# First query chunk and expert chunks in two transfers each, and tanh ahead of casts, in a two-layer attention and expert kernel

## The diff under test

The first query chunk arrives in two transfers of 512 columns with a semaphore each. ScalarE casts its first half between the norm and the input's high parts, VectorE subtracts it between the normalisation and the input's low parts; the second half is cast and subtracted where the chunk was before. The fourth queries copy stands ahead of the norm of tiles 2 and 3. Every expert chunk arrives in two transfers: gate and up (1,408 columns), which waits for the low parts of gate and up, and down (768 columns), which waits for the low part of down; the order of the first issues changes with that. In layer 0, ScalarE's tanh stands ahead of the casts of a step that has both. In layer 1 the last expert chunk's gate and up are cast and subtracted in step 8 in place of step 9.

```diff
--- before.py
+++ after.py
@@ -93,7 +93,7 @@
 
 GATES = ((1, 2, 4, 6, 7, 9, 10, 12, 14, 15), (0, 1, 2, 3, 5, 7, 8, 9, 10))
 
-SPLITS = ((1, 4, 7, 10, 13, 16), (1, 2, 3, 5, 6, 7, 9))
+SPLITS = ((1, 4, 7, 10, 13, 16), (1, 2, 3, 5, 6, 7, 8))
 
 DOWN_SPLITS = ((3, ) + SPLITS[0][1:], (1, 2, 3, 5, 6, 8, 9))
 
@@ -214,7 +214,8 @@
         a_in = [sem(f"a_in{i}") for i in range(RAW_A)]
         o_in = [sem(f"o_in{i}") for i in range(CC)]
         f_in = [sem(f"f_in{i}") for i in range(RAW_F)]
-        s_b13 = sem("b13_in")
+        d_in = [sem(f"d_in{i}") for i in range(RAW_F)]
+        s_b13, s_q_half = sem("b13_in"), sem("q_half_in")
         NSMALL = 6
 
         block = ctx.enter_context(nc.Block())
@@ -242,34 +243,49 @@
                 sp.wait_ge(sem("out0"), 2 * (PAIRS - OUTS + cc) + 2)
                 sp.dma_start(w_out1[:, (PAIRS + cc) % OUTS, :], t["att1"][cc][:, O1:W_ATT1]).then_inc(o_in[cc], 16)
 
-            def ff(n):
-
+            def experts(n):
+                return t["ff0"][n] if n < CHUNKS[0] else t["ff1"][n - CHUNKS[0]]
+
+            def ff_gate_up(n):
+                m = n - RAW_F
+                if m >= 0:
+                    sp.wait_ge(sem("f_lo"), m + 1)
+                if m == 0:
+                    sp.wait_ge(sem("up_lo"), 1)
+                sp.dma_start(f_raw[:, n % RAW_F, 0:DOWN], experts(n)[:, 0:DOWN]).then_inc(f_in[n % RAW_F], 16)
+
+            def ff_down(n):
                 m = n - RAW_F
                 if m >= 0:
                     sp.wait_ge(sem("d_lo"), m + 1)
-                if m == 0:
-                    sp.wait_ge(sem("up_lo"), 1)
-                src = t["ff0"][n] if n < CHUNKS[0] else t["ff1"][n - CHUNKS[0]]
-                sp.dma_start(f_raw[:, n % RAW_F, :], src).then_inc(f_in[n % RAW_F], 16)
+                sp.dma_start(f_raw[:, n % RAW_F, DOWN:W_FF], experts(n)[:, DOWN:W_FF]).then_inc(d_in[n % RAW_F], 16)
+
+            def ff(n):
+                ff_gate_up(n)
+                ff_down(n)
 
             x_tiles = t["x"].rearrange("(t p) d -> p t d", p=P)
             sp.dma_start(xs[:, QS:QS + 2, :], x_tiles[:, QS:QS + 2, :]).then_inc(x_in[0], 16)
-            att(0)
+            sp.dma_start(a_raw[:, 0, 0:HALF_Q0], t["q0"][0][:, 0:HALF_Q0]).then_inc(s_q_half, 16)
+            sp.dma_start(a_raw[:, 0, HALF_Q0:W_Q0], t["q0"][0][:, HALF_Q0:W_Q0]).then_inc(a_in[0], 16)
             att(1)
             sp.dma_start(first[:], t["first"]).then_inc(s_first, 16)
             att(2)
             sp.dma_start(xs[:, 0:2, :], x_tiles[:, 0:2, :]).then_inc(x_in[1], 16)
             for n in range(3, 6):
                 att(n)
-            ff(0)
+            ff_gate_up(0)
             att(6)
-            ff(1)
+            ff_down(0)
+            ff_gate_up(1)
             att(7)
+            ff_down(1)
             sp.dma_start(b13[:], t["b13"]).then_inc(s_b13, 16)
+            att(8)
             ff(2)
-            att(8)
+            ff_gate_up(3)
             att(9)
-            ff(3)
+            ff_down(3)
 
             sp.wait_ge(sem("b13_parts"), 2)
             sp.wait_ge(sem("consts"), 2)
@@ -879,6 +895,7 @@
                     act.wait_ge(sem("down1"), m - CHUNKS[0] + 1)
                 elif m >= 0:
                     act.wait_ge(sem("down0"), 2 * m + 2)
+                act.wait_ge(d_in[n % RAW_F], 16 * (n // RAW_F + 1))
                 nc.scalar.activation(f_hi[:, n % 2, DOWN:W_FF], f_raw[:, n % RAW_F, DOWN:W_FF], ACT.Copy)\
                     .then_inc(sem("d_hi"), 1)
 
@@ -894,16 +911,18 @@
 
             for i in (0, 1):
                 norm(0, i)
+            act.wait_ge(s_q_half, 16)
+            nc.scalar.activation(a_hi[:, 0, 0:HALF_Q0], a_raw[:, 0, 0:HALF_Q0], ACT.Copy).then_inc(sem("q_half_hi"), 1)
             for i in (0, 1):
                 normed_high(0, i)
-            att_high(0)
+            act.wait_ge(a_in[0], 16)
+            nc.scalar.activation(a_hi[:, 0, HALF_Q0:W_Q0], a_raw[:, 0, HALF_Q0:W_Q0], ACT.Copy).then_inc(sem("a_hi"), 1)
             att_high(1)
             act.wait_ge(s_first, 16)
-            for i in range(3):
+            for i in range(4):
                 queries_copy0(i)
             for i in (2, 3):
                 norm(0, i)
-            queries_copy0(3)
             queries_copy0(4)
             act.wait_ge(a_in[ATT0 % RAW_A], 16 * (ATT0 // RAW_A + 1))
             out_high(0)
@@ -974,11 +993,11 @@
                     for half in (0, 1):
                         ff_high(0, half)
                     router_exp0()
+                if s in GATES[0]:
+                    tanh(0, GATES[0].index(s))
                 if s in SPLITS[0]:
                     for half in (0, 1):
                         ff_high(1 + SPLITS[0].index(s), half)
-                if s in GATES[0]:
-                    tanh(0, GATES[0].index(s))
                 if s == GATES[0][-1] + 1:
                     act.wait_ge(sem("down0"), PIECES0)
                     nc.scalar.activation(th_f[:].rearrange("p t d -> p (t d)"), ps[:, B_F, :], ACT.Tanh, scale=0.5)\
@@ -1242,7 +1261,7 @@
                 else:
                     dve.wait_ge(sem("a_hi_first"), n - 1)
                 hi, lo = parts(n)
-                for c in (slice(0, HALF_Q0), slice(HALF_Q0, W_Q0)):
+                for c in (slice(0, HALF_Q0), slice(HALF_Q0, W_Q0))[n == 0:]:
                     nc.vector.tensor_tensor(lo[:, c], a_raw[:, n % RAW_A, c], hi[:, c].bitcast(F32), ALU.subtract)\
                         .then_inc(sem("q_lo"), 1)
 
@@ -1274,6 +1293,9 @@
             moments_two(0)
             normalise(0, 0)
             normalise(0, 1)
+            dve.wait_ge(sem("q_half_hi"), 1)
+            nc.vector.tensor_tensor(a_lo[:, 0, 0:HALF_Q0], a_raw[:, 0, 0:HALF_Q0], a_hi[:, 0, 0:HALF_Q0].bitcast(F32),
+                                    ALU.subtract).then_inc(sem("q_lo"), 1)
             normed_low(0, 0)
             normed_low(0, 1)
             query_low(0)
```

## What the kernel has to compute

```python
x = L0_attn_x
xn = _layernorm(x, axis=-1)
s = _L0_attn_ref(xn, ...)             # q = xn @ Wq + bq, k, v; softmax(q k / sqrt(128) + mask) v @ Wo + bo
g = _silu(_L0_ffn_ref(xn, ...))       # shared expert + 2 of 8 experts
x = x + s * g
xn = _layernorm(x, axis=-1)
s = _L1_attn_ref(xn, ...)             # q, k, v, rotary positions, window, sinks, @ out_w.T + out_b
g = _silu(_L1_ffn_ref(xn, ...))       # shared expert + 6 of 16 experts
x = x + s * g

# an expert, in both layers:
h = silu(xf @ W1.T + B1) * (xf @ W3.T + B3)     # gate and up
out = h @ W2.T + B2                              # down
```

## Baseline

| | before |
|---|---|
| median of 3 runs | 229.97 us (229.07 to 230.74) |
| the profiled execution | 230.25 us, span 228.4 us on its slowest core (7) |
| spans of the 8 cores | 226.1, 226.1, 226.4, 227.1, 226.3, 225.9, 227.3, 228.4 us |
| granted TensorE clock of the 8 cores | 1.0, 1.0, 0.995, 0.992, 0.992, 0.998, 0.992, 0.985 |
| busy share, core 7 | TensorE 93%, VectorE 62%, ScalarE 66%, GpSimd 69% |
| DMA, core 7 | 32.46 MB, 142 GB/s |

### One profiled run, no edit

How to read it: one execution, slowest core, us unless ns; L and a number is a source line. 1 busy time by engine, 2 the same in 40 slices (tenths; PEclk the granted TensorE clock), 3 DMA queues, 4 the chain that set the end, 5 groups by cost and what they waited for, 6 DMA issues and landing times. The chain is left out here.

```text
span 228.4 us, 4632 instructions; the slowest of 8 cores (225.9 to 228.4 us)
## 1 busy us (share of the span) xinstructions
PE 213.2 (93%) x1547; PEld 194.2 (85%) x1547; DVE 142.7 (62%) x428; ACT 151.0 (66%) x363; POOL 157.6 (69%) x225
## 2 busy tenths in 40 slices
PE   6799989999999999999998998889999999998992
PEld 2589879998999999999994886779899899997991
DVE  2667757777646364554746598994887777463233
ACT  6578695769588595759485625679729769658311
POOL 8047489499919979816989875679968899932800
PEclk9999999999999999999999999979999999999799
DMA  5989949314187867452039650500532014410000
GB/s 127 290 242 297 329 182 299 119 56 155 52 254 232 316 193 279 136 202 95 0 98 270 246 197 0 197 0 3 189 120 85 0 41 158 149 50 0 0 3 23
DMA packets 6831, 32.46 MB, mean 142 GB/s; under 512 B 1159, under 2 KB 1816, under 8 KB 5016
## 3 DMA queue, kind: packets, MB, share of 16 engines
q1 hardware_dynamic: 6808, 32.17, 42.9%
HBM read 31.98 MB, written 0.13 MB: 141 GB/s over the span
## 5 line engine op out<-in xcount | busy, mean ns | idle before, releaser
L331 POOL TENSOR_TENSOR f_lo<-f_raw,f_hi 128x256 fp32r<-128x256 f32 (+2 forms) x117 | 83.8, 720 | 31.4 <-ACT f_hi L874 20.0
L331 POOL TENSOR_TENSOR a_lo<-a_raw,a_hi 128x256 fp32r<-128x256 f32 x52 | 38.6, 742 | 8.7 <-ACT a_hi L853 5.3
L431 PE MATMUL ps<-f_hi,xt_hi 128*128 128x352 f32 x72 | 24.0, 334 | 0.1
L433 PE MATMUL ps<-f_hi,xt_lo 128*128 128x352 f32 x72 | 23.7, 329 | 0.0
L432 PE MATMUL ps<-f_lo,xt_hi 128*128 128x352 f32 x72 | 23.6, 328 | 0.0
L1202 DVE SCALAR_TENSOR_TENSOR sil<-th,ps 128x352 f32<-128x352 f32 x19 | 9.9, 520 | 19.8 <-ACT th L836 19.8
L874 ACT ACTIVATE f_hi<-f_raw 128x704 fp32r<-128x704 f32 x26 | 19.3, 803 | 0.0
L431 PE MATMUL ps<-a_hi,xt_hi 128*128 128x256 f32 (+1 forms) x56 | 17.6, 314 | 1.6 <-DVE qt_lo L1396 1.1
L1301 DVE CUSTOM_DVE_ANT_0 ps<-ps,first 128x128 f32<-128x128 f32 (+1 forms) x32 | 10.9, 381 | 11.9 <-PE ps L568 11.9
L1012 ACT ACTIVATE prb<-ps,negmax 128x256 f32<-128x256 f32 x32 | 14.8, 477 | 4.5 <-DVE negmax L1420 4.5
L1104 DVE TENSOR_TENSOR ht_lo<-ps,ht_hi 120x384 fp32r<-120x384 f32 x19 | 10.5, 555 | 11.5 <-ACT ht_hi L842 11.5
(11 more groups left out here) (188 smaller groups left out, 699.8 us busy)
## 6 DMA issues: line engine op xcount, KB each, us to landing
f_raw<-in_ff SPq DMA_DIRECT2D x14, 1088.0 KB, 6.5
a_raw<-in_att SPq DMA_DIRECT2D x12, 768.0 KB, 7.6
a_raw<-in_q SPq DMA_DIRECT2D x4, 512.0 KB, 6.7
w_out<-in_att SPq DMA_DIRECT2D x4, 512.0 KB, 9.5
bqkv<-in_bqkv SPq DMA_DIRECT2D x3, 512.0 KB
xs<-in_x SPq DMA_DIRECT2D x2, 256.0 KB, 6.5
first<-in_first SPq DMA_DIRECT2D x1, 312.0 KB, 7.9
rope<-in_rope SPq DMA_DIRECT2D x1, 256.0 KB
```

The lines of the kernel that those rows point to most:

```text
L331: last = nc.gpsimd.tensor_tensor(lo[:, c], raw[:, c], hi[:, c], ALU.subtract)
L431: nc.tensor.matmul(dst, l_hi, r_hi, start=start, stop=False)
L433: return nc.tensor.matmul(dst, l_lo, r_hi, start=False, stop=stop)
```

## Forecast, written ahead of the run

TensorE, busy for 93% of the span, was taken as the bound. Start 0.8, first gate 0.6, end 1.0 and clock 0.4 sum to 2.8 us off 229.97, or 227.2 us, between 225.5 and 229.3.

## Measured

The edit saved 0.69% of the run time.

| | before | after |
|---|---|---|
| median of 20 runs | 230.59 us | 229.14 us |
| ratio, 95% interval | | 0.9931 (0.9911 to 0.9951) |
| profiled execution | 230.25 us, slowest span 228.4 us | 229.15 us, slowest span 227.3 us |
| spans of the 8 cores | 226.1, 226.1, 226.4, 227.1, 226.3, 225.9, 227.3, 228.4 us | 227.3, 224.5, 225.8, 226.5, 226.2, 225.4, 226.5, 226.5 us |

The change takes 0.7% off, 0.0069 x 230.59 = 1.6 us, where 2.8 us were forecast. The ratio leaves out runs in which one die ran slower at a lower granted clock (two of the 20 runs after, up to 241.69 us).

The account below looks back on a forecast made before the run.

Parts of the forecast that it names:

- the clock: Right after TensorE's wait near the end, granted clock 0.72 for 6 us, a loss up to 1.7 us; 0.4 us counted.
- the start: First query chunk in halves: queries start near 8.1 us, 1.0 us earlier, of which 0.8 us was counted.
- the first gate: Tanh put ahead of 1.5 us of casts: 0.6 us back from TensorE's 0.91 us wait for the hidden tile.
- the end: Last expert chunk's cast (1.48 us) made a step earlier empties TensorE's 1.03 us wait for a copy: 1.0 us.
- the landing of the attention weights: At the start, TensorE may meet these weights, landing at a full DMA's rate; so 0.8 us counted of 1.0.
- The expert transfers: Splitting them frees and fills buffers earlier, but no engine waits for one of them: no gain.

## Looking back

### Why the forecast of 2.8 us was wrong

The forecast named the right place for most of the gain and counted 1.8 us in three others, of which two gave nothing and the third, the clock, stays open. What was measured is 1.6 us (ratio 0.9931, 0.9911 to 0.9951), and the main cause is one entry of the change: the gate and up of layer 1's last expert chunk are cast and subtracted one step earlier. With this entry alone on the kernel before, the ratio is 0.9937 (0.9907 to 0.9966); with everything else of the change and without it, 1.0003 (0.9970 to 1.0036). The step that failed is the start, counted at 0.8 us, and after it the first gate, counted at 0.6. That the end gave 0.46 us more than was counted covers a part of this, and was luck.

**The end: right mechanism, too small.** The forecast counted 1.0 us, TensorE's wait for a ScalarE copy that stood behind 1.48 us of casts. The stretch from the last scores of layer 1 to the end fell from 21.38 to 19.92 us (medians of the 8 cores), 1.46 us. The wait of 1.02 us is gone. So is a second one that the forecast didn't see, 0.73 us on GpSimd's low part of the same chunk, which began only when the late cast was done; in its place 0.61 us are left that TensorE waits for VectorE's low part of a hidden tile. These come to 1.02 + 0.73 - 0.61 = 1.14 us; the other 0.3 us stand in no list of waits and stay open. Moving a cast moved everything that hangs on it.

**The clock: not settled, and it falls elsewhere as well.** 0.4 us were counted for the granted clock of 0.72 seen near the end. Three of 8 cores had a stretch with lowered clock there before (0.72 to 0.81 over 6 us), and it cost each of them 0.8 us (22.16 against 21.37 us), where the forecast had allowed up to 1.7; after the change no core had it. But with everything except the end's entry, where both waits stand as before, no core of the profiled run had it either. Of the runs that the ratios use, only the mean clock of each core is on record: it was 0.988 or less on 25 of 96 cores before and on 20 of 72 without the entry, on 14 of 144 with the whole change and on 1 of 48 with the entry alone. So the earlier cast probably makes such falls rarer; what that is worth in the time of a run is not shown. Besides, a fall between 150 and 160 us, which the forecast didn't price, costs a core 1.4 us (60.9 against 59.5 us from the first to the last scores of layer 1). It hit 2 of 8 cores before and 4 after, and none to 2 in the six variants, one of which has only the end's entry and one everything but it. Whether the change makes it more frequent, one profiled run of each cannot say; the slowest core often has it. Core 0 and core 1 of the run after, the same window:

```profile
150.00:160.00 10.00, 9.62 (x64) 8.72 (x65) 7.71 (x24) 7.91 (x21) 8.66 (x13) 0.83 0.15 61
...
150.00:160.00 10.00, 9.97 (x81) 8.76 (x83) 7.04 (x21) 8.33 (x21) 9.32 (x14) 1.00 0.01 4
```

The first number behind the last bracket is the granted clock: 0.83 on one core and 1.00 on the other, for the same program at about the same place. Within these 10 us the first core had 3.4 us, from 151.5 us on, at a granted clock of 0.50, the lower of the two levels (1.2 GHz). Both had TensorE waiting 1.7 to 1.8 us for a hidden tile just before, so that wait alone does not decide it.

**The start: the step that failed.** The forecast had queries 1.0 us earlier and kept 0.8 us of it. Three things went wrong. First, it took the half chunk to be there when ScalarE wants it. On the slowest core ScalarE waited 1.67 us for it, and since ScalarE works in order, the input's high parts behind it were late too, 3.55 us after the input landed where 2.41 us had been enough. Over the cores, queries began 3.8 to 5.1 us after the input landed, where they had begun 5.1 to 5.2 us after it: 1.3 us gained on some cores and nothing on others, 0.56 us by the median. By the first scores that lead is gone and more: they come 0.9 us later after the input than before (21.29 against 20.43 us).

Second, on the cores that had a lead, TensorE waits at about 12 us for ScalarE's copy of the first queries, which stands behind the cast of the second query chunk, and that cast waits for its transfer (1.39 us on one core). In four runs with this start, 13 of 32 cores began queries 0.7 us or more sooner than before, and 10 of these waited there, nine of them 0.55 to 1.32 us; before, no core did. It is the first mistake again: an operation that waits for a transfer holds back the work behind it.

Third, the forecast suspected the landing of the attention weights; a kernel that let them land 1.7 us earlier had its first scores at the very same 25.16 us. What the traces show instead is a collision. The queries copy moved ahead of the norm pushes VectorE's low part of the fourth chunk to about 17.3 us, just when the first attention weights land and GpSimd begins to cast them. If GpSimd is first, VectorE's subtraction of 0.68 us takes 1.53 us, and TensorE waits for it. It happened on 1 of 8 cores before and on 5 after, and a second time at 21 to 22 us on none and on 4. With GpSimd's two casts held until VectorE was through, it happened on none, and the first scores came 20.72 us after the input instead of 21.29; three other kernels with the same start and the collisions had 20.97 to 21.19, so 0.2 to 0.6 us of the 0.9 are the collision's. How much of the time of a run this is stays open: the ratio of that kernel, 0.9874, has an interval (0.9811 to 0.9937) that reaches the changed kernel's, and the ratio with everything but the end's entry, 1.0003, has one (0.9970 to 1.0036) that allows anything from no loss to one of 0.8 us. The stretches do not add up to the time either: by the median core the end, the middle and the start give 1.46 + 0.07 - 0.86 = 0.7 us, and the slowest core's time fell by 1.6. Nor was the order of copy and norm put back alone, so that it causes the later start of VectorE is read from the order of the rows, not tried.

The Trainium skill, "SBUF — State Buffer", section "SBUF: two separate sides", says that VectorE and GpSimd share a port pair which is "an exclusive lock, not a bandwidth split", that an operation of VectorE with two inputs in SBUF needs it when GpSimd reads SBUF, and that whoever starts first has it for its whole instruction. The traces agree in both directions: with GpSimd first, VectorE's 0.68 us became 1.53; with VectorE first, GpSimd's cast of 1.04 us took 1.22 to 1.62, and in the kernel before it did so on 7 of 8 cores. Two of VectorE's copies from PSUM took 1.11 us beside a busy GpSimd, as they do in the kernel before (1.11 to 1.16).

**The first gate: a wait moved.** The forecast counted 0.6 us for tanh ahead of 1.5 us of casts. The wait of 0.91 us for the hidden tile did go. But ScalarE's work in that step is the same, and its copy of the transposed hidden tile still comes behind the casts, two more casts and a copy. TensorE now waits 1.17 us for the low part of that tile, one piece of work later. The stretch over this place, from the second to the fourth head's scores, grew from 12.21 to 12.39 us. The three stretches behind it gave 0.54 and 0.07 us and took 0.33. With tanh put back behind the casts they all went back to within 0.1 us of what they were before.

**The expert transfers: right.** No gain was forecast from them. With single transfers in the old order, all else as changed, the ratio to the kernel before was 0.9935 against 0.9931.

### What to carry to other kernels

When a wait is closed by moving work on an engine that works in order, follow that engine's list to the next thing TensorE needs: if the work between is the same, the wait only moves on. It closes where the moved work lands in a step with room, as the last chunk's cast did. An operation pulled forward in such a list must have its data by then, since one that waits for a transfer holds up all behind it. And before moving subtractions or casts of VectorE in time, look at what GpSimd does between SBUF and SBUF at the new place: being second cost VectorE 0.85 us here on an operation of 0.68.

### What the runs showed of the hardware

- The same stretch of the kernel repeats on 8 cores and in several runs within 0.2 us (19.91 to 20.09 us for the end, 19.91 to 19.94 on most), while the time from the input's landing to the first scores differs by up to 2 us between cores of one run. Comparing stretches found a gain of 1.46 us and a loss of 0.9 us where the spans of single cores overlapped.
- Loading 384 KB less let the weights behind them land 1.7 us earlier and brought the first scores no nearer; the collision then stood on 7 of 8 cores (5 with the full load), and the third query chunk's low part was stretched as well (2.1 us for two subtractions).
